# Another order of the same operations inside a slot of a gated delta-rule kernel

**Trace summary.** How to read it: one execution, slowest core, us unless ns; L and a number is a source line. 1 busy time by engine, 2 the same in 40 slices (tenths; PEclk the granted TensorE clock), 3 DMA queues, 4 the chain that set the end, 5 groups by cost and what they waited for, 6 DMA issues and landing times.

```text
span 5139.6 us, 82547 instructions; the slowest of 8 cores (5116.4 to 5139.6 us)
## 1 busy us (share of the span) xinstructions
PE 4509.2 (88%) x27936; PEld 2286.8 (44%) x27936; DVE 2182.8 (42%) x3714; ACT 2266.5 (44%) x3474; POOL 945.1 (18%) x1321
## 2 busy tenths in 40 slices
PE   4887787887888887769998999899999889999997
PEld 2444444444444444554443444344444334444443
DVE  3787787787787777752221122001100220010023
ACT  2566666666666666651110000443243234324421
POOL 0133333333333333330000000100000000000000
PEclk8999999999999999879999999999999999999998
DMA  6222222222222222227444383745543455554443
GB/s 86 48 64 65 67 64 63 65 64 67 61 64 63 64 64 67 60 61 186 117 103 127 127 263 132 164 77 104 106 77 70 82 116 109 98 108 83 82 69 96
DMA packets 191333, 469.36 MB, mean 91 GB/s; under 512 B 19408, under 2 KB 78032, under 8 KB 180560
## 3 DMA queue, kind: packets, MB, share of 16 engines
q0 software_dynamic: 70224, 226.78, 26.2%
q1 hardware_dynamic: 118400, 220.51, 13.5%
q10 hardware_dynamic: 2304, 16.78, 1.0%
HBM read 597.96 MB, written 92.80 MB: 134 GB/s over the span
## 4 chain that ended last, share of the span: by engine, by line
PE 72%; DVE 8%; ACT 8%; issue 7%; DMA 4%; ACTq 0%; DVEq 0%; another core or an unknown queue 0%; POOL 0%; SPq 0%; POOLq 0%
PE bank L796 17%; PE bank L529 11%; PE bank L822 11%; PE bank L730 9%; PE bank L746 8%; PE bank L580 4%; PE bank L828 3%; ACT rawp L892 2%; DVE cbc L1178 2%; PE bank L572 2%; PE bank L816 2%; ACT qa L888 2%; ACT rn L950 2%; DVE P L1203 2%; ACT WA L898 1%
## 5 line engine op out<-in xcount | busy, mean ns | idle before, releaser
L529 PE MATMUL bank<-xTb,wb 128*128 128x512 bf16 x4096 | 1100.3, 387 | 0.4
L796 PE MATMUL bank<-x1b,sg 128*128 128x512 bf16 x4096 | 890.6, 381 | 24.2 <-ACT sg L1045 14.0
L1045 ACT ACTIVATE sg<-raw 128x2048 bf16<-128x2048 bf16 x254 | 482.5, 1904 | 705.7 <-PE bank L822 348.8
L1145 DVE SCALAR_TENSOR_TENSOR qa<-rawp,cw,qa 128x512 f32<-128x512 f32 x640 | 581.7, 910 | 473.5 <-ACT rawp L892 470.3
L796 PEld LDWEIGHTS bank<-x1b,sg 128*128 128x128 bf16 x4096 | 401.8, 98 | 512.1 <-issue 32.8
L822 PE MATMUL bank<-sg,h 128*128 128x512 bf16 x2560 | 555.1, 379 | 0.0
L1186 DVE SCALAR_TENSOR_TENSOR Zt<-Zt,bank 128x512 bf16<-128x512 bf16 x768 | 501.2, 680 | 66.5 <-PE bank L580 65.9
L746 PE MATMUL bank<-wo,og 128*128 128x512 bf16 x2048 | 447.5, 382 | 27.6 <-DMA og<-og_s 19.2
L529 PEld LDWEIGHTS bank<-xTb,wb 128*128 128x128 bf16 x4096 | 359.2, 99 | 231.1 <-issue 25.2
L730 PE MATMUL bank<-xTb,wb 128*128 128x512 bf16 x2048 | 444.1, 380 | 2.7 <-DVE ogu L1250 2.7
L572 PE MATMUL bank<-Am,Zt 128*128 128x128 bf16 x3072 | 287.0, 224 | 115.6 <-DVE Zt L1186 107.8
(11 more groups left out here) (148 smaller groups left out, 5575.0 us busy)
## 6 DMA issues: line engine op xcount, KB each, us to landing
raw<-up_d POOLq DMA_DIRECT2D x128, 512.0 KB, 5.9
raw<-down_d POOLq DMA_DIRECT2D x128, 512.0 KB, 6.0
cbc<-crow_s SPq DMA_DIRECT2D x128, 258.0 KB, 4.2
wb<-wqkv_d POOLq DMA_DIRECT2D x64, 512.0 KB, 5.2
ebc<-erow_s SPq DMA_DIRECT2D x128, 256.0 KB, 3.2
wo<-wob_s SPq DMA_DIRECT2D x32, 1024.0 KB, 13.0
ou_s<-ogu SPq DMA_DIRECT2D x128, 128.0 KB, 3.2
wob_s<-wout_d POOLq DMA_DIRECT2D x32, 512.0 KB, 5.4
```

The lines of the kernel that those rows point to most:

```text
L529: mm = e.matmul(pb[b % 2][:, :], blk128(wb[tile % 2], cc), blk512(xTb, ts * NCC + cc), start=(cc == 0), stop=(cc == 15))
L796: mm = e.matmul(bank8[j % 8][:, :], blk128(sgu, cc), blk512(x1b, s * NCC + cc), start=(cc == 0), stop=(cc == NCC - 1))
L1045: e.sign(out=sg[u % 4][:, :], in_=raw[r % 3][:, :]).then_inc(a_sg, 1)
L1145: e.scalar_tensor_tensor(out=acc[:, :], in0=src, scalar=w, in1=acc[:, :], op0=ALU.mult, op1=ALU.add).then_inc(v_ct if j < 3 else v_cv, 1)
```

**Old kernel.**

| | us |
|---|---|
| median of 3 runs | 5157.09 |
| lowest and highest of the 3 | 5154.5, 5240.37 |
| time of the profiled execution | 5141.09 |
| span of the profiled execution, slowest core | 5139.6 |
| busy in it: TensorE | 4509.2 |
| busy in it: ScalarE | 2266.5 |
| busy in it: VectorE | 2182.8 |
| busy in it: GpSimd | 945.1 |

**Reference program.**

```python
qkv = jnp.einsum('btc,dc->btd', x, W_qkv)
decay = jnp.exp(-dt * jnp.exp(A_log))
xp = jnp.pad(qkv, ((0, 0), (KC - 1, 0), (0, 0)))
qkv_c = sum((xp[:, j:j + Tq, :] * conv_w[:, j] for j in range(KC)))   # KC = 4
q = _l2norm(qkv_c[..., :QD].reshape(Bq, Tq, NK, DK))                  # 16 heads of 128
k = _l2norm(qkv_c[..., QD:2 * QD].reshape(Bq, Tq, NK, DK))
v = qkv_c[..., 2 * QD:].reshape(Bq, Tq, NK, P, DV)                    # P = 2

def step(S, inp):
    q_t, k_t, v_t, b_t, d_t = inp
    Sk = jnp.einsum('bhi,bhipj->bhpj', k_t, S)
    dv = b_t[..., None] * (v_t - Sk)
    upd = jnp.einsum('bhi,bhpj->bhipj', k_t, dv)
    S = S * d_t[:, :, None, :, None] + upd
    o = jnp.einsum('bhi,bhipj->bhpj', q_t, S)
    return (S, o)

out = out * rsqrt(mean(out * out) + EPS_RMS) * norm_w * silu(z)
x = _layernorm(x + out @ W_out.T)
x = _layernorm(x + relu(x @ sign(up).T * up_scale) @ sign(down).T * ...)
```

**Modification.** Three of the four lists are put in another order; no operation is added, removed or resized. TensorE: the product that sums the squares of a query or key block (`m3 <- onesq, sq`) moves from behind the second refinement group to right behind refinement 4. ScalarE: the square that feeds it goes ahead of the fourth residual cast; the logarithm of its result goes ahead of the output's square, the exponential behind residual casts 1 and 5; the evictions of the first block (`keep(b)`) go behind residual casts 2 and 6, and residual cast 3 ahead of the output's norm. VectorE: every tap of the convolution moves one or more places back, the decay sums move ahead of the normalisation, and the third refinement ahead of the output's scaling.

```diff
@@ TensorE, inside the slot
                 if late:
                     refine(pb_, 4)
+                if 0 <= qb < 128:
+                    e.wait_ge(a_qs, qb + 1)
...
+                    e.matmul(m3[:, :], onesq[:, :], sq[:, :], start=True, stop=True
+                             ).then_inc(t_qn, 1)
                 project(3)
                 if state:
                     state_and_output(u)
                 project(2)
                 if early:
                     residual(pa_, 1)
                 if late:
                     residual(pb_, 5)
                 project(4)
                 if early:
                     refine(pa_, 1)
                 if late:
                     refine(pb_, 5)
                 project(3)
-                if 0 <= qb < 128:
-                    e.wait_ge(a_qs, qb + 1)
...
-                    e.matmul(m3[:, :], onesq[:, :], sq[:, :], start=True, stop=True
-                             ).then_inc(t_qn, 1)
                 if early:
                     residual(pa_, 2)
@@ ScalarE, inside the slot
-                if late:
-                    residual(pb_, 4)
                 if 0 <= qb < 128:
                     e.wait_ge(v_cv, qk_block(qb) + 1)
                     if qb > 0:
                         e.wait_ge(t_qn, qb)
                     e.activation(out=sq[:, :], in_=qa[qb % 4][:, :], func=AF.Square
                                  ).then_inc(a_qs, 1)
+                if late:
+                    residual(pb_, 4)
...
-                if state:
-                    e.wait_ge(t_o, u + 1)
-                    if u > 0:
-                        e.wait_ge(t_rm, u)
-                    e.activation(out=osq[:, :], in_=m2[:, :], func=AF.Square).then_inc(a_os, 1)
-                if early:
-                    residual(pa_, 1)
-                if late:
-                    residual(pb_, 5)
                 if 0 <= qb < 128:
                     e.wait_ge(t_qn, qb + 1)
...
                     e.activation(out=rn[:, :], in_=m3[:, :], func=AF.Ln, scale=2.0 ** 20,
                                  bias=qnb[:, :]).then_inc(a_ql, 1)
+                if state:
+                    e.wait_ge(t_o, u + 1)
+                    if u > 0:
+                        e.wait_ge(t_rm, u)
+                    e.activation(out=osq[:, :], in_=m2[:, :], func=AF.Square).then_inc(a_os, 1)
+                if early:
+                    residual(pa_, 1)
+                if late:
+                    residual(pb_, 5)
+                if 0 <= qb < 128:
                     e.wait_ge(a_ql, qb + 1)
                     e.activation(out=rn[:, :], in_=rn[:, :], func=AF.Exp, scale=-0.5,
                                  bias=qne[:, :]).then_inc(a_rn, 1)
-                if b < 256:
-                    keep(b)
                 if early:
                     residual(pa_, 2)
                 if late:
                     residual(pb_, 6)
+                if b < 256:
+                    keep(b)
+                if late:
                     e.wait_ge(t_kt, pb_ + 1)
...
                     e.copy(out=kt[pb_ % 2][:, :], in_=m0[:, 0:256]).then_inc(a_kt, 1)
+                if early:
+                    residual(pa_, 3)
                 if state:
                     e.wait_ge(t_rm, u + 1)
...
-                if early:
-                    residual(pa_, 3)
                 if 0 <= pa_ + 1 < 128:
                     decay(pa_ + 1)
@@ VectorE, inside the slot
-                if tail:
-                    conv(b - 1, 1)
                 if early:
                     e.wait_ge(t_gk, pa_ + 1)
                     e.wait_ge(a_D, pa_ + 1)
...
                 if tail:
-                    conv(b - 1, 2)
+                    conv(b - 1, 1)
                 if late:
                     refine(pb_, 4)
                 if tail:
-                    conv(b - 1, 3)
+                    conv(b - 1, 2)
...
                 if late:
                     refine(pb_, 5)
-                if head:
-                    conv(b, 1)
-                if 0 <= qb < 128:
-                    normalise(qb)
+                if tail:
+                    conv(b - 1, 3)
                 if early:
                     refine(pa_, 2)
                 if late:
                     refine(pb_, 6)
+                if 0 <= pa_ + 1 < 128:
+                    decay_sum(pa_ + 1)
+                if 0 <= qb < 128:
+                    normalise(qb)
                 if head:
-                    conv(b, 2)
+                    conv(b, 1)
+                if early:
+                    refine(pa_, 3)
                 if state:
...
                     e.tensor_tensor(out=og_[u % 2][:, :], in0=m2[:, :], in1=rs[:, :], op=ALU.mult
                                     ).then_inc(v_o, 1)
-                if 0 <= pa_ + 1 < 128:
-                    decay_sum(pa_ + 1)
+                if head:
+                    conv(b, 2)
                 if head:
                     conv(b, 3)
-                if early:
-                    refine(pa_, 3)
                 gates(s + 17)
```

More of the change, by code:

```diff
@@ L656, in _ @@
                     refine(pb_, 4)
+                if 0 <= qb < 128:
+                    e.wait_ge(a_qs, qb + 1)
+                    if u > 0:
+                        e.wait_ge(a_rl, u)
+                    elif qb > 0:
+                        e.wait_ge(a_ql, qb)
+                    e.matmul(m3[:, :], onesq[:, :], sq[:, :], start=True, stop=True
+                             ).then_inc(t_qn, 1)
                 project(3)
@@ L670, in _ @@
                 project(3)
-                if 0 <= qb < 128:
-                    e.wait_ge(a_qs, qb + 1)
-                    if u > 0:
-                        e.wait_ge(a_rl, u)
-                    elif qb > 0:
-                        e.wait_ge(a_ql, qb)
-                    e.matmul(m3[:, :], onesq[:, :], sq[:, :], start=True, stop=True
-                             ).then_inc(t_qn, 1)
                 if early:
@@ L934, in _ @@
                     e.copy(out=Am[pa_ % 2][:, :], in_=bkA[:, :]).then_inc(a_A, 1)
+                if 0 <= qb < 128:
+                    e.wait_ge(t_qn, qb + 1)
+                    if qb > 0:
+                        e.wait_ge(v_qn, qb)
+                    else:
+                        e.wait_ge(v_const, 10)
+                    e.activation(out=rn[:, :], in_=m3[:, :], func=AF.Ln, scale=2.0 ** 20,
+                                 bias=qnb[:, :]).then_inc(a_ql, 1)
                 if state:
@@ L944, in _ @@
                 if 0 <= qb < 128:
[L945 to L951, removed]
                     e.wait_ge(a_ql, qb + 1)
```

**Effect.** The edit saved 3.1% of the run time.

| | before | after |
|---|---|---|
| undisturbed runs, us | 5145.76 to 5157.09 | 4987.14 and 4996.87 |
| ratio, 95% interval | 1 | 0.9689 (0.9654 to 0.9723) |
| span of the profiled execution, us | 5139.6 | 4985.6 |
| median core of each die, us | 5129.2, 5131.4 | 4962.7, 4978.8 |
| TensorE, ScalarE, VectorE busy, us | 4509.2, 2266.5, 2182.8 | 4482.9, 2257.8, 2219.3 |

The kernel is faster by 3.1%. The forecast of 4990 us, with a range of 4925 to 5070 us, holds.

A forecast was written before the change was run, and what follows sets the result against it. VectorE, busy plus one wait, was taken to fill the slot: 16.7 us falls to 13.3 busy plus 1.5 to 1.9 waiting, about 15.1; over 111 filled slots some 170 us, giving 4990 us, between 4925 and 5070.

The forecast's parts named there:

- its one large wait: VectorE in the chunk slots: waits 328 us for the evicted projection in the stretch, which with 1300 us busy fills its time.
- 1.5 to 1.9 of waiting: VectorE's remaining waits a slot, for the handoffs to refinements one and two, estimated at 0.4 and 1.1 us.
- some 170 us less in 111 slots with projection fill: Chunk slots with projection fill: about 111 of them, each 1.5 to 1.6 us shorter, some 170 us.
- the 150 us that ScalarE stood ahead of the logarithm: ScalarE idle in the stretch; with the norm product ahead of the projection fill it takes the logarithm there.
- TensorE's 163 us at the refinement: TensorE's wait in the stretch; residual casts going ahead of the evictions were to end most of it.
- The slots that the forecast called without projections: 17 slots without projections, forecast to gain little.
- The forecast's way to a slower time: Convolutions bunched behind the last refinements delay the next decay product: 1 us more a slot, about 5270 us; slower by over 2%: 0.04.
- Its other part: In the slower case, the square taken before the residual cast also waits on the last convolution; within the same 1 us a slot.

**Why the prediction was right.**

**What bounded the slot.** Where the change acts the kernel runs in slots, one chunk of 128 time steps each. The forecast read VectorE as the engine that paces the slot, because its busy time and its one large wait together filled it, and said that this wait would go. That is the main cause of the measured 3.1%. From 330 to 1960 us VectorE waited 328 us for the evicted projection before (3.4 us in each of 97 slots) and not at all after; in its place stand 161.5 us at the refinement updates, 1.5 us in each of 106 slots. The typical slot on core 2 fell from 16.7 to 15.1 us.

**How near the sum came.** The forecast had 13.3 us of busy time and 1.5 to 1.9 of waiting, a slot of about 15.1 us, and some 170 us less in 111 slots with projection fill. Measured were 13.65 us busy, 1.5 waiting and, on core 2, 169 us less from the first chunk to the last: 160 in the slots with projection fill, and 9 in the last ones, which have none and of which the forecast expected little. That the total fell within 10 us of the forecast is partly luck, since several departures from it nearly cancel: the longer decay sums (0.35 us a slot), the lower clock in 14 of 110 slots of core 2 (a mean of 15.3 us instead of 15.1), and the later first chunk on one side, a wait at the low end of its range and the last slots on the other.

**What makes the wait go.** The gain comes only when VectorE's order and ScalarE's order fit. With VectorE's new list alone the ratio was 0.994: the wait moved from the convolution to the second refinement (306 us), since the cast of the residual ahead of it still stood on ScalarE behind logarithm, exponential and evictions. With the new lists of TensorE and ScalarE alone it was 1.050: the late evictions then held up the old convolution, which stood ahead of the refinements. An order that removes a wait on one engine puts it on another until that engine's list is changed too.

**Which moves carry it.** Here the forecast's account was off, though its sum did not rest on it. The sum was not divided by move; the moves were argued by the waits that they end: the early norm product by the 150 us that ScalarE stood ahead of the logarithm, the late evictions by TensorE's 163 us at the refinement. The decay sums came in only as something that the convolution stands behind. The runs show other sizes. With the norm product alone put back late the ratio was 0.974, half a per cent worse than the change; with the decay sums alone put back it was 1.012, some 4.5% worse, the smaller part of it the wait and the larger the lower clock behind that wait. Moving the decay sums alone in the kernel before gave 0.984, half of the whole gain. A wait in the list is not the worth of ending it: of the 1.5 us a slot that ScalarE had stood ahead of the logarithm, the early product gained 0.6 us on the typical slot (15.7 to 15.1 us), and TensorE's wait at the refinement was down from 1.7 to 0.6 us a slot by the other moves alone. The wait that was worth more is not in the forecast, though it stands in the same list of waits of the kernel before:

```profile
ACT Dx L904 <- DVE cbc L1178: 179.6, 97, 2.2
```

The decay exponential stands ahead of the second eviction and of the next slot's casts in ScalarE's list, so 1.9 us of waiting a slot there held up all of them. With the decay sums put back late in the changed kernel TensorE stood 2.6 us a slot for the first of these casts.

**The late evictions gained nothing beside the early norm product.** The forecast counted moving the evictions behind the residual casts as what ends TensorE's wait. With them put back early the kernel took 4922.63 us, about 65 us less than the change. Two of the moves ended the same wait. While the norm product was late, the late evictions, together with the third residual cast ahead of the output's norm, were worth 2% (0.994 to 0.974; the two were not moved apart). Once it was early, ScalarE stood 1.30 us ahead of the second residual cast, and an eviction pair of about 1.25 us fitted in: TensorE's wait there was 0.2 us in the stretch with the evictions late and 9.2 us with them early.

**What was given back.** Late evictions also held back the cast of the keys, so that GpSimd scaled the keys beside VectorE's decay sums, which then took 1.48 us a slot in place of 1.13. With the key cast alone put ahead of the evictions, which stayed late, the decay sums took 1.13 us again and the kernel 4916 us, a ratio of 0.956. So the change as it stands leaves about 1.3% on the table, by a cast in the wrong place.

**The slots ahead of the first chunk.** The slots that the forecast called without projections are the last 17. The first ones, which have projection fill but no chunk yet, stand in no term of its sum, and they lost. On cores whose granted clock was 0.96 to 1.00 from 150 to 200 us, the first chunk starts at 216 to 227 us in the changed kernel and the four variants with the early norm product, and at 203 to 216 us in the kernel before and the three variants that have it late. The change with the norm product alone put back late, with its square and logarithm, shows that this move is the cause: 208 to 209 us, against 217 to 222 us with the change. From 80 to 205 us TensorE of core 2 stood 24.2 us for the square with the change, 7.0 with the product late again, and 12.7 before. These slots have no refinements for the product to be early for. In TensorE's list 7 of the slot's 32 projection matmuls now stand ahead of the product, where 19 stood before, so TensorE comes to it before ScalarE has the square; that it stands there is from the traces, the reason from the lists. In the profiled execution of the change two cores had a lower granted clock there, 0.79 and 0.76, and started at 233 and 237 us; the second is the slowest core, so some 15 us of its time belong to that execution and not to the order.

**The slower way.** The forecast's way to a slower time was a bunched convolution that delays the decay product and the transposes behind it. That wait did appear, 156 us for TensorE in the stretch against 47 before, but VectorE's waits at the refinements, which stand behind the transposes in TensorE's list, still came to only 1.5 us a slot. Its other part, that ScalarE's square waits for the last convolution, came to 39.4 us in 26 of the 106 slots.

**What to carry to other kernels.**

When engines work through fixed lists, find the engine whose busy time and waits fill the period, then look at what stands ahead of each operation that it waits for on the other engines, and change both lists together; one alone only renames the wait. Do not price a move by the wait that it ends: put single moves back one at a time, since two of them may end the same wait, and a small one that stands ahead of many others (here the decay sums, whose exponential stands ahead of an eviction and the next slot's casts) may carry most. After the change, look for operations that grew longer: 0.34 to 0.45 us on the four decay sums of a slot was the trace of a cast one place too late.

**What the runs showed of the hardware.**

VectorE operations with both inputs in SBUF grow longer beside GpSimd: a decay sum took 340 ns alone and 454 ns beside the key scaling (medians), and a convolution tap 0.74 us alone and 1.40 us while GpSimd worked on the first estimate and the keys. The refinement update, which reads one input from PSUM, took 0.68 us in both places. The Trainium skill, page "GPSIMD Engine Reference", section "Specifications", states that GpSimd shares its SBUF interfaces with VectorE and that VectorE instructions with two SBUF inputs contend; these rows agree.

The granted clock fell behind a wait of TensorE that comes back in every slot, in nearly every slot where that wait was longest. With the decay sums late TensorE stood 2.5 us (median) ahead of the solve, and on core 2 the clock fell 109 times in 110 filled slots, from 2.4 to 1.2 GHz, at the end of that wait; it averaged 0.90 over 1630 us. With the change the recurring wait is 1.5 us, ahead of the transposes, and the clock fell 14 times; with the key cast ahead of the evictions it is 1.2 us, and the clock fell once. In the kernel before the longest of its recurring waits is 1.7 us, ahead of a refinement, and the clock fell 9 times, so the count does not follow this one wait alone. A slot of the change with such a fall took 16.7 us (median), one without 15.1. The Trainium skill, page "TensorE: Matmul & The Clock Gate", section "What's actually happening", says that the clock is set by how busy the engine has been of late; the falls behind TensorE's waits fit that, though no run here varied one wait alone.
